# Cross-attention and a routed feed-forward layer on one core: token layout, the return of routed rows and the last down products changed

## The chip, the core and the metric

The kernel runs on one core of one Trainium2 chip. The metric is the device time of one execution in microseconds (us). Of the kernel before there are three timed runs.

## What is computed

Four batches of 512 tokens with 128 features pass through two residual blocks: cross-attention with 16 heads of 8 features over 77 context rows, and a feed-forward layer of eight experts with 512 hidden features, of which every token uses its best two.

```python
x = x + xattn(layernorm(x), ctx_768, ...)     # 16 heads, 77 keys, no mask
x_flat = layernorm(x).reshape(-1, 128)         # 2048 tokens
top_v, top_i = top_k(x_flat @ gate_w.T, 2)
probs = softmax(top_v)
for e in range(8):
    hidden = silu(x_flat @ wg[e].T) * (x_flat @ wu[e].T)
    acc += combine[e][:, None] * (hidden @ wd[e].T)
x = x + acc
```

## The kernel before, in words

The engines run programs of their own that meet at semaphores. SP (SyncE) issues most DMAs, POOL (GpSimd) the indirect ones and a few elementwise pieces, PE (TensorE) the matrix products, ACT (ScalarE) copies out of PSUM and activations, DVE (VectorE) the rest.

*Layout.* `xb` and `x2` hold a batch as 128 partitions by four token blocks t (`LT = 4`) by 128 features. Before, token 128 t + p of the batch stands in partition p, block t: the loads (`load_x`, L322) and the stores (L394) therefore move one row of 512 B for each partition and block.

*Attention and routing.* A list of steps (`steps`) that all engines walk does the attention of the four batches in a software pipeline. At its end each token's two experts are known, and POOL scatters the normalized rows by expert into DRAM (`xg`, `dispatch`, L481), two rows for each token. A row carries its probability and its return row, 2 x token + k, which the table `ret_row` (an iota, L436) gives.

*Expert tiles.* 39 tiles of 128 rows, c = 0 to 38 (`LAST` is 38), go through a pipeline (`step(t, c)` of every engine, called by `pipeline` up to c = 40). In step c, PE makes the gate and up products of tile c (L569 to L571), transposes the input of tile c + 1 (L574, into the PSUM bank `work[0]`), transposes the hidden values of tile c - 1 (L579) and makes the down product of tile c - 2: eight matmuls (L591) into the bank `work[1]`. DVE multiplies that by the probability into a slot of `ysb` (L880, L881, semaphore `s_y`), and POOL scatters the slot's rows to their return rows in DRAM (`yr`, L501, semaphores `s_ret`). Since there is one bank, the down product of a tile waits until DVE has read the one before it (`at_least(pe, s_y, t - 2)`). Steps 39 and 40 have no gate and up products: they are the drain.

*The end.* When all 39 returns have landed (L388), SP issues four loads, one for each batch (L390): 512 KB of `yr` into `yb`, as four rows of 1 KB for each partition. DVE adds them to `x2`, for each batch the first choices and then the second (two TENSOR_TENSOR of 128x512, L1037, both inputs in SBUF, each waiting for the one before through `s_fin`), and SP stores each batch as it is done (L394), in the order 0, 1, 2, 3.

Of the kernel before, what the change touches and what calls it, by code (L numbers as in the profile page):

```python
# [5 lines left out]
ALU = mybir.AluOpType  # L6
# [7 lines left out]
P = 128  # L14
B, L, D = 4, 512, 128
LT = L // P
NT = B * LT
# [4 lines left out]
E, I, TOPK = 8, 512, 2  # L22
# [22 lines left out]
PHASE_MAX = max(b - a for a, b in zip(PHASE_AT, PHASE_AT[1:]))  # L45
EULER = 2.718281828459045
YR = 4


def xattn_moe(nc, x, ctxT, wq, bq, stack, wk, wv, wo, bo, gateT, wgu, wd, low, out):  # L50
# [3 lines left out]
    with ExitStack() as ctx:  # L54
# [3 lines left out]
        def sem(name):  # L58
            return ctx.enter_context(nc.semaphore(name))
# [148 lines left out]
        s_ret = [sem(f"s_ret{n}") for n in range(YR)]  # L208
        s_ks3 = sem("s_ks3"); s_end = sem("s_end"); s_second = sem("s_second");
        s_yb = [sem(f"s_yb{n}") for n in range(B)]  # L210
        s_fin = sem("s_fin")

# [91 lines left out]
        def pipeline(eng, step):  # L306
# [3 lines left out]
            for t in range(STOP, LAST + 3):  # L310
                step(t, t)

        def at_least(eng, s, value):
            if not isinstance(value, int) or value > 0:
                eng.wait_ge(s, value)

        block = ctx.enter_context(nc.Block())

        @block.sync
        def _(sp):  # L320
            def load_x(b):
                sp.dma_start(xb[:, b], x[b].rearrange("(t p) d -> p t d", p=P)).then_inc(s_x[b], 16)  # L322

            def load_wgu(e):
                sp.dma_start(wgu_s[:, e % STAGED, :], wgu[e]).then_inc(s_wgu[e], 16)


            load_x(0)
            for dst, src in ((ctxT_s[0:C], ctxT[0:C]), (wk_s[0:C], wk[0:C])):
                sp.dma_start(dst, src).then_inc(s_wk, 16)  # L330
            for b in range(1, B):
                load_x(b)
            for e in range(STAGED):
                load_wgu(e)
            for b in range(B):
                sp.wait_ge(s_nm, b + 1)
                for n in range(2):
                    sp.dma_start(qs[b % 2][ROW_MAX + n:P:32, :, :].bitcast(F32),
                                 nmT[H * n:H * n + H, b % 2, :].bitcast(F32)).then_inc(s_nmd[b % 2], 16)
                if b == 0:  # L340
                    for e in range(E):
                        sp.dma_start(wd_s[:, e, :], wd[e]).then_inc(s_wd, 16)
                    sp.wait_ge(s_pad, 1)
                    sp.dma_start(xg[E * SPAN:E * SPAN + P * DUMMY, :].rearrange("(n p) w -> p n w", p=P),
                                 padrow[:, None, :].to_broadcast([P, DUMMY, ROWW])).then_inc(s_padw, 16)
                if b == 1:
                    for e in range(STAGED, E):
                        sp.wait_ge(s_wlo, e - STAGED + 1)
                        load_wgu(e)

            blocks = xg.rearrange("(n p) w -> n p w", p=P)

            def load(t, c):
                blk = sp.value_load(tile_block[0:1, bass.ds(t, 1)], min_val=0, max_val=E * SPAN // P + DUMMY - 1)

                at_least(sp, s_t, t - 1)
                at_least(sp, s_meta, t - 1)
                sp.dma_start(xt[:, c % 2, :],
                             blocks[bass.ds(blk, 1)].rearrange("a p w -> (a p) w")).then_inc(s_ld[c % 2], 16)

            def pads():
                sp.wait_ge(s_end, 1)
                for e in range(E):
                    at = sp.value_load(pad_at[0:1, e:e + 1], min_val=e * SPAN, max_val=e * SPAN + B * L)  # L364
                    sp.dma_start(xg[bass.ds(at, P), :], padrow[:]).then_inc(s_padw, 16)

            for t in range(FIRST):
                if t == PHASE_AT[0]:
                    sp.wait_ge(s_tab, 1)
                    sp.wait_ge(s_x2, 1)  # L370
                    for b in range(PHASE_BATCHES[0]):
                        sp.wait_ge(s_disp[b], 16 * LT * TOPK)
                elif t == PHASE_AT[1]:
                    sp.wait_ge(s_tab, 2)
                    sp.wait_ge(s_disp[2], 16 * LT * TOPK)
                elif t == PHASE_AT[2] - 5:
                    pads()
                elif t == PHASE_AT[2]:
                    sp.wait_ge(s_tab, 3)
                    sp.wait_ge(s_disp[3], 16 * LT * TOPK)  # L380
                    sp.wait_ge(s_padw, 16 * (E + 1))
                load(t, t)
            with sp.Fori(FIRST // 2, (TILES - 1) // 2) as i:
                for c in range(2):
                    load(2 * i + c, FIRST + c)
            load(LAST, LAST)
            for n in range(YR):
                sp.wait_ge(s_ret[n], 16 * ((TILES + YR - 1 - n) // YR))  # L388
            for b in range(B):
                sp.dma_start(yb[:, LT * b:LT * b + LT].rearrange("p t k d -> p t (k d)"),  # L390
                             yr[TOPK * L * b:TOPK * L * (b + 1), :].rearrange("(t p k) d -> p t (k d)", p=P, k=TOPK)).then_inc(s_yb[b], 16)
            for b in range(B):
                sp.wait_ge(s_fin, 2 * b + 2)
                sp.dma_start(out[b].rearrange("(t p) d -> p t d", p=P), x2[b]).then_inc(s_out, 16)  # L394
            sp.wait_ge(s_out, 16 * B)

        @block.gpsimd
        def _(pool):
# [28 lines left out]
            for j in range(2):  # L427
# [5 lines left out]
                      allow_small_or_imprecise_dtypes=True).then_inc(s_cst, 1)  # L433
            pool.iota(head[:], [[SPAN, E]], base=0, channel_multiplier=0,
                      allow_small_or_imprecise_dtypes=True).then_inc(s_cst, 1)
            pool.iota(ret_row[:], [[TOPK * P, NT], [1, TOPK]], base=0, channel_multiplier=TOPK,  # L436
                      allow_small_or_imprecise_dtypes=True).then_inc(s_cst, 1)
            rstd_1(1)
            pool.memset(padrow[:], 0.0).then_inc(s_pool, 1)
# [91 lines left out]
            for t in range(10, FIRST):  # L531
                step(t, t)
            pipeline(pool, step)

        @block.tensor
        def _(pe):
# [9 lines left out]
            def step(t, c):  # L546
# [34 lines left out]
                if c >= 2:  # L581
# [4 lines left out]
                    else:  # L586
                        down_e = expert[c - 2]
                    pe.wait_ge(s_hT, t - 1)
                    at_least(pe, s_y, t - 2)
                    for n in range(IC):  # L590
                        last = nc.tensor.matmul(work[1][:, 0:D], hT[:, c % 2, P * n:P * n + P],  # L591
                                                wd_s[:, bass.ds(down_e, 1), D * n:D * n + D].rearrange("p a n -> p (a n)"),
                                                start=(n == 0), stop=(n == IC - 1))
                    last.then_inc(s_d, 1)
# [119 lines left out]
        def _(act):  # L714
# [113 lines left out]
                    nc.scalar.activation(gexp[:], gap[:], ACT.Exp).then_inc(s_gexp, 1)  # L828

            pipeline(act, step)  # L830

        @block.vector
        def _(dve):
# [31 lines left out]
            def step(t, c):  # L865
# [9 lines left out]
                if c >= 2:  # L875
# [2 lines left out]
                    at_least(dve, s_ret[slot], 16 // YR * (t - 2 - slot))  # L878
                    dve.wait_ge(s_meta, t - 1)
                    V.tensor_copy(ridx[:, slot:slot + 1], meta[:, bass.ds(t - 2, 1), 1])  # L880
                    V.tensor_scalar(ysb[:, slot, :], work[1][:, 0:D], meta[:, bass.ds(t - 2, 1), 0], None, ALU.mult).then_inc(s_y, 1)  # L881
                if c + 1 <= LAST:
                    dve.wait_ge(s_ld[(c + 1) % 2], 8 * (t + 1 - (c + 1) % 2) + 16)
                    V.tensor_copy(meta[:, bass.ds(t + 1, 1), :].rearrange("p a w -> p (a w)"), xt[:, (c + 1) % 2, D:D + 2]).then_inc(s_meta, 1)
# [146 lines left out]
                        V.tensor_copy(pad_at[:], head[0:1, :]).then_inc(s_end, 1)  # L1031

            pipeline(dve, step)
            for b in range(B):
                dve.wait_ge(s_yb[b], 16)
                for k in range(TOPK):
                    V.tensor_tensor(x2[b], x2[b], yb[:, LT * b:LT * b + LT, k, :], ALU.add).then_inc(s_fin, 1)  # L1037
                    dve.wait_ge(s_fin, 2 * b + k + 1)


# ---- launch: one core. The host only lays the inputs out: transposes, heads grouped in quads.
# [51 lines left out]
```

## Time and profile before

| | |
|---|---|
| time, median of three runs | 288.05 us (286.11 to 289.06) |
| time of the profiled execution | 288.48 us |
| its span | 286.7 us |
| mean granted TensorE clock | 0.874 of full speed |
| busy: PE / DVE / ACT / POOL | 82% / 54% / 46% / 38% of the span |
| moved by DMA | 19.41 MB, mean 68 GB/s |

The span is the stretch from the first to the last record of the profiled execution; 1.78 us of its time lie around the span. In the chain that ended last, PE makes up 65%, but at the very end of the span PE does nothing: from about 271 us on, the page shows transfers and adds of DVE alone.

### The profile page before, as it was taken

What the parts mean: (1) busy time and instruction counts of PE and PEld (TensorE: products, weight loads), DVE (VectorE), ACT (ScalarE), POOL (GpSimd) and SP (SyncE); (2) the same over time, 40 slices, a digit from 0 to 9 for tenths busy, and PEclk for the clock granted to TensorE, in tenths of its full rate; (3) what the DMA queues carried; (4) which work ended last, traced back from release to release, by engine and by line L of the source; (5) the groups of instructions that cost most, each with busy time, mean ns of one, the idle gap of its engine ahead of it and who ended that gap; (6) DMA issues with size and microseconds to landing.
All of it is one profiled execution on the core that took longest, in us unless ns stands there. A gap on an engine that the chain in (4) does not pass through costs nothing.

```text
span 286.7 us, 5404 instructions
## 1 busy us (share of the span) xinstructions
PE 234.1 (82%) x1341; PEld 174.7 (61%) x1342; DVE 155.8 (54%) x592; ACT 131.6 (46%) x228; POOL 107.9 (38%) x129
## 2 busy tenths in 40 slices
PE   7667887978797997975899998499999999999600
PEld 6245542644374554433468987388888888888500
DVE  5769265544617653766566687144545454545215
ACT  3470566596343354484345544245454545454200
POOL 6227014363100723456073557624232424233410
PEclk9966897799688699599559999899999999999955
DMA  6900280043000110000121113311111111111048
GB/s 174 344 1 1 97 270 3 0 163 141 0 9 3 38 39 9 27 29 9 31 63 51 48 38 110 96 39 47 48 48 39 46 33 42 46 34 40 11 173 266
DMA packets 19835, 19.41 MB, mean 68 GB/s; under 512 B 2866, under 2 KB 16503, under 8 KB 19814
## 3 DMA queue, kind: packets, MB, share of 16 engines
q1 hardware_dynamic: 16704, 14.66, 16.1%
q0 software_dynamic: 2272, 4.24, 4.5%
q10 hardware_dynamic: 838, 0.25, 0.4%
q8 instruction: 10, 0.16, 0.2%
q14 instruction: 11, 0.09, 0.1%
HBM read 12.60 MB, written 6.73 MB: 67 GB/s over the span
## 4 chain that ended last, share of the span: by engine, by line
PE 65%; DVE 15%; issue 6%; DMA 3%; ACT 3%; SPq 3%; POOL 2%; POOLq 0%; ACTq 0%; DVEq 0%
PE work L591 12%; PE st L569 7%; PE opv L664 6%; PE st L570 6%; PE st L571 6%; PE opv L579 6%; PE st L654 5%; PE work L638 4%; DVE nmx L950 2%; PE work L672 2%; PE work L541 2%; PE work L574 2%; PE work L695 2%; DMA xs<-yr 1%; SPq L364 1%
## 5 line engine op out<-in xcount | busy, mean ns | idle before, releaser
L501 POOL DMA_INDIRECT yr<-xb,ridx x39 | 38.5, 986 | 68.0 <-DVE xb L881 66.6
L481 POOL DMA_INDIRECT xg<-xs,row x32 | 32.7, 1022 | 36.4 <-DVE row L1029 28.1
L732 ACT ACTIVATE qt<-st 128x512 f32<-128x512 f32 x39 | 23.4, 599 | 43.8 <-PE st L571 43.7
L591 PE MATMUL work<-wd_s,xnT 128*128 x312 | 42.3, 279 | 1.1 <-DVE xb L881 1.1
L591 PEld LDWEIGHTS work<-wd_s,xnT 128*128 128x128 f32 x312 | 38.8, 195 | 1.6 <-issue 1.6
L809 ACT ACTIVATE ex<-st 77x1024 f32<-77x1024 f32 x32 | 32.7, 1022 | 14.6 <-PE st L654 14.4
L950 DVE TENSOR_REDUCE nmx<-work 128x4 f32<-128x308 f32 x64 | 26.6, 472 | 19.4 <-PE work L638 19.3
L569 PE MATMUL st<-split,qs_odd 128*128 x78 | 35.2, 451 | 1.3 <-DVE qs_odd L869 1.3
L869 DVE TENSOR_TENSOR qs_odd<-work,qs_odd 128x128 fp32r<-128x128 f32 x39 | 11.3, 291 | 45.4 <-ACT qs_odd L736 45.4
L570 PE MATMUL st<-split,qs_odd 128*128 x78 | 31.6, 405 | 0.0
L571 PE MATMUL st<-split,qs_odd 128*128 x78 | 31.4, 402 | 0.0
L874 DVE TENSOR_TENSOR osb<-st,qt 128x512 f32<-128x512 f32 x39 | 26.6, 682 | 0.9 <-PE st L571 0.9
L744 ACT COPY xnT<-opv 128x512 f32<-128x512 f32 x39 | 22.9, 587 | 8.1 <-PE opv L579 8.1
L579 PE MATMUL opv<-ident,osb 128*128 128x128 f32 x156 | 23.9, 276 | 0.0
L664 PE MATMUL opv<-ex,vp 77*32 77x512 f32 x128 | 22.1, 771 | 0.0
L579 PEld LDWEIGHTS opv<-ident,osb 128*128 128x128 f32 x156 | 18.6, 142 | 3.5
L569 PEld LDWEIGHTS st<-split,qs_odd 128*128 128x128 f32 x78 | 15.4, 197 | 5.7 <-issue 3.5
L736 ACT CAST qs_odd<-work 128x128 fp32r<-128x128 f32 x39 | 10.4, 266 | 14.8 <-PE work L574 14.8
L571 PEld LDWEIGHTS st<-split,qs_odd 128*128 128x128 f32 x78 | 15.1, 193 | 3.4
L570 PEld LDWEIGHTS st<-split,qs_odd 128*128 128x128 f32 x78 | 15.3, 196 | 1.9
L423 POOL TENSOR_TENSOR rstd<-ve,negpow 128x4 f32<-128x4 f32 x4 | 4.1, 1025 | 28.1 <-DVE ve L851 28.1
L638 PE MATMUL work<-split 128*128 128x308 f32 x32 | 10.7, 450 | 4.5 <-DVE nmx L950 4.0
(166 smaller groups left out, 385.2 us busy)
## 6 DMA issues: line engine op xcount, KB each, us to landing
wgu_s<-wgu_dram SPq DMA_DIRECT2D x8, 512.0 KB, 5.4
xb<-xg SPq DMA_DIRECT2D x39, 65.0 KB, 1.8
wd_s<-wd_dram SPq DMA_DIRECT2D x8, 256.0 KB, 4.5
xs<-yr SPq DMA_DIRECT2D x4, 512.0 KB, 5.1
xb<-x_dram SPq DMA_DIRECT2D x4, 256.0 KB, 5.8
yr<-xb,ridx POOLq DMA_INDIRECT x39, 2.2
xg<-padrow SPq DMA_DIRECT2D x8, 65.0 KB
xg<-xs,row POOLq DMA_INDIRECT x32, 2.4
```

Of the source, the lines that this page charges most:

```text
L481: pool.indirect_dma_start(out=xg, out_offset=bass.IndirectOffsetOnAxis(ap=row[:, t, k:k + 1], axis=0), in_=xs[:, t, k, :], in_offset=None) ...
L501: pool.indirect_dma_start(out=yr, out_offset=bass.IndirectOffsetOnAxis(ap=ridx[:, slot:slot + 1], axis=0), in_=ysb[:, slot, :], in_offset= ...
L569: nc.tensor.matmul(st[:, 2 * n + c % 2, :], ehi[:, c % 2, :], whi_e, start=True, stop=False)
L570: nc.tensor.matmul(st[:, 2 * n + c % 2, :], ehi[:, c % 2, :], wlo_e, start=False, stop=False)
L571: nc.tensor.matmul(st[:, 2 * n + c % 2, :], elo[:, c % 2, :], whi_e, start=False, stop=True).then_inc(done, 1)
L579: last = nc.tensor.transpose(opv[:, P * n:P * n + P], hid[:, (c + 1) % 2, P * n:P * n + P], ident[:])
L591: last = nc.tensor.matmul(work[1][:, 0:D], hT[:, c % 2, P * n:P * n + P], wd_s[:, bass.ds(down_e, 1), D * n:D * n + D].rearrange("p a n -> ...
L664: last = nc.tensor.matmul(opv[32 * g:32 * g + 32, :], vp[:, b, i // 2, i % 2, g, :], ex[:, (2 * n + g // 2) % ER, g % 2, :], start=(i % 2 ...
L732: nc.scalar.activation(sg[:, c % 2, :], st[:, c % 2, :], ACT.Silu).then_inc(s_silu, 1)
L809: nc.scalar.activation(ex[:, n % ER], st[0:M, 2 * (n % 2):2 * (n % 2) + 2, :], ACT.Exp, scale=SCALE).then_inc(s_e, 1)
L874: V.tensor_tensor(hid[:, c % 2, :], st[:, 2 + c % 2, :], sg[:, c % 2, :], ALU.mult).then_inc(s_hid, 1)
L950: V.tensor_reduce(nmx[:, b % 2, lt, :, i], w[:, 0:G * M].rearrange("p (g m) -> p g m", g=G), X, ALU.max, negate=True).then_inc(s_mx, 1)
```

## The change

It has four parts.

1. *Token layout.* Partition p now holds the four neighbouring tokens 4p to 4p + 3 of a batch. Loads of x move 2 KB in one piece for each partition, the loads of `yr` 4 KB in one piece, the stores of half a batch 1 KB. The iota `ret_row` gives the return rows of the new layout.
2. *Return loads on two queues.* `load_y` is called for batches 0 and 2 on SP, and for 1 and 3 on ACT, which waits for the same `s_ret` semaphores.
3. *Adds on two engines by half batches.* `add_y` takes a batch as two halves of two token blocks, with two adds of 128x256 each. DVE does batches 0, 1 and 3, POOL does batch 2, each batch with a semaphore of its own. SP stores each half batch, still in the order of the batches.
4. *Down bank of the drain.* The down product of step 39 (tile 37) goes into `work[0]`, the one of step 40 (tile 38) into `work[1]`, and both wait for one `s_y` less (`t - 3`).

```diff
--- before.py
+++ after.py
@@ -45,6 +45,7 @@
 PHASE_MAX = max(b - a for a, b in zip(PHASE_AT, PHASE_AT[1:]))
 EULER = 2.718281828459045
 YR = 4
+HALVES = 2
 
 
 def xattn_moe(nc, x, ctxT, wq, bq, stack, wk, wv, wo, bo, gateT, wgu, wd, low, out):
@@ -208,7 +209,7 @@
         s_ret = [sem(f"s_ret{n}") for n in range(YR)]
         s_ks3 = sem("s_ks3"); s_end = sem("s_end"); s_second = sem("s_second");
         s_yb = [sem(f"s_yb{n}") for n in range(B)]
-        s_fin = sem("s_fin")
+        s_fin = [sem(f"s_fin{b}") for b in range(B)]
 
 
 
@@ -310,16 +311,31 @@
             for t in range(STOP, LAST + 3):
                 step(t, t)
 
+        def down_bank(c):
+            return work[0] if c == LAST + 1 else work[1]
+
         def at_least(eng, s, value):
             if not isinstance(value, int) or value > 0:
                 eng.wait_ge(s, value)
 
+        def load_y(eng, b):
+            eng.dma_start(yb[:, LT * b:LT * b + LT].rearrange("p t k d -> p (t k d)"),
+                          yr[TOPK * L * b:TOPK * L * (b + 1), :].rearrange("(p t k) d -> p (t k d)", p=P, k=TOPK)).then_inc(s_yb[b], 16)
+
+        def add_y(eng, b):
+            eng.wait_ge(s_yb[b], 16)
+            for n in range(HALVES):
+                ts = slice(LT // HALVES * n, LT // HALVES * n + LT // HALVES)
+                for k in range(TOPK):
+                    eng.tensor_tensor(x2[b][:, ts], x2[b][:, ts], yb[:, LT * b:LT * b + LT, k, :][:, ts], ALU.add).then_inc(s_fin[b], 1)
+                    eng.wait_ge(s_fin[b], 2 * n + k + 1)
+
         block = ctx.enter_context(nc.Block())
 
         @block.sync
         def _(sp):
             def load_x(b):
-                sp.dma_start(xb[:, b], x[b].rearrange("(t p) d -> p t d", p=P)).then_inc(s_x[b], 16)
+                sp.dma_start(xb[:, b], x[b].rearrange("(p t) d -> p t d", p=P)).then_inc(s_x[b], 16)
 
             def load_wgu(e):
                 sp.dma_start(wgu_s[:, e % STAGED, :], wgu[e]).then_inc(s_wgu[e], 16)
@@ -386,13 +402,14 @@
             load(LAST, LAST)
             for n in range(YR):
                 sp.wait_ge(s_ret[n], 16 * ((TILES + YR - 1 - n) // YR))
+            for b in (0, 2):
+                load_y(sp, b)
             for b in range(B):
-                sp.dma_start(yb[:, LT * b:LT * b + LT].rearrange("p t k d -> p t (k d)"),
-                             yr[TOPK * L * b:TOPK * L * (b + 1), :].rearrange("(t p k) d -> p t (k d)", p=P, k=TOPK)).then_inc(s_yb[b], 16)
-            for b in range(B):
-                sp.wait_ge(s_fin, 2 * b + 2)
-                sp.dma_start(out[b].rearrange("(t p) d -> p t d", p=P), x2[b]).then_inc(s_out, 16)
-            sp.wait_ge(s_out, 16 * B)
+                for n in range(HALVES):
+                    sp.wait_ge(s_fin[b], 2 * n + 2)
+                    sp.dma_start(out[b].rearrange("(p t) d -> p t d", p=P)[:, LT // HALVES * n:LT // HALVES * n + LT // HALVES],
+                                 x2[b][:, LT // HALVES * n:LT // HALVES * n + LT // HALVES]).then_inc(s_out, 16)
+            sp.wait_ge(s_out, 16 * HALVES * B)
 
         @block.gpsimd
         def _(pool):
@@ -433,7 +450,7 @@
                       allow_small_or_imprecise_dtypes=True).then_inc(s_cst, 1)
             pool.iota(head[:], [[SPAN, E]], base=0, channel_multiplier=0,
                       allow_small_or_imprecise_dtypes=True).then_inc(s_cst, 1)
-            pool.iota(ret_row[:], [[TOPK * P, NT], [1, TOPK]], base=0, channel_multiplier=TOPK,
+            pool.iota(ret_row[:].rearrange("p (b t) k -> p b t k", b=B), [[TOPK * L, B], [TOPK, LT], [1, TOPK]], base=0, channel_multiplier=TOPK * LT,
                       allow_small_or_imprecise_dtypes=True).then_inc(s_cst, 1)
             rstd_1(1)
             pool.memset(padrow[:], 0.0).then_inc(s_pool, 1)
@@ -531,6 +548,7 @@
             for t in range(10, FIRST):
                 step(t, t)
             pipeline(pool, step)
+            add_y(pool, 2)
 
         @block.tensor
         def _(pe):
@@ -586,9 +604,9 @@
                     else:
                         down_e = expert[c - 2]
                     pe.wait_ge(s_hT, t - 1)
-                    at_least(pe, s_y, t - 2)
+                    at_least(pe, s_y, t - 3 if c > LAST else t - 2)
                     for n in range(IC):
-                        last = nc.tensor.matmul(work[1][:, 0:D], hT[:, c % 2, P * n:P * n + P],
+                        last = nc.tensor.matmul(down_bank(c)[:, 0:D], hT[:, c % 2, P * n:P * n + P],
                                                 wd_s[:, bass.ds(down_e, 1), D * n:D * n + D].rearrange("p a n -> p (a n)"),
                                                 start=(n == 0), stop=(n == IC - 1))
                     last.then_inc(s_d, 1)
@@ -828,6 +846,10 @@
                     nc.scalar.activation(gexp[:], gap[:], ACT.Exp).then_inc(s_gexp, 1)
 
             pipeline(act, step)
+            for n in range(YR):
+                act.wait_ge(s_ret[n], 16 * ((TILES + YR - 1 - n) // YR))
+            for b in (1, 3):
+                load_y(act, b)
 
         @block.vector
         def _(dve):
@@ -878,7 +900,7 @@
                     at_least(dve, s_ret[slot], 16 // YR * (t - 2 - slot))
                     dve.wait_ge(s_meta, t - 1)
                     V.tensor_copy(ridx[:, slot:slot + 1], meta[:, bass.ds(t - 2, 1), 1])
-                    V.tensor_scalar(ysb[:, slot, :], work[1][:, 0:D], meta[:, bass.ds(t - 2, 1), 0], None, ALU.mult).then_inc(s_y, 1)
+                    V.tensor_scalar(ysb[:, slot, :], down_bank(c)[:, 0:D], meta[:, bass.ds(t - 2, 1), 0], None, ALU.mult).then_inc(s_y, 1)
                 if c + 1 <= LAST:
                     dve.wait_ge(s_ld[(c + 1) % 2], 8 * (t + 1 - (c + 1) % 2) + 16)
                     V.tensor_copy(meta[:, bass.ds(t + 1, 1), :].rearrange("p a w -> p (a w)"), xt[:, (c + 1) % 2, D:D + 2]).then_inc(s_meta, 1)
@@ -1031,11 +1053,8 @@
                         V.tensor_copy(pad_at[:], head[0:1, :]).then_inc(s_end, 1)
 
             pipeline(dve, step)
-            for b in range(B):
-                dve.wait_ge(s_yb[b], 16)
-                for k in range(TOPK):
-                    V.tensor_tensor(x2[b], x2[b], yb[:, LT * b:LT * b + LT, k, :], ALU.add).then_inc(s_fin, 1)
-                    dve.wait_ge(s_fin, 2 * b + k + 1)
+            for b in (0, 1, 3):
+                add_y(dve, b)
 
 
 # ---- launch: one core. The host only lays the inputs out: transposes, heads grouped in quads.
```

The end of SP's program before (the file's last rows; `xs<-yr` is the load into `yb`):

```order
L358 DMA xb<-xg 128x130
L390 DMA xs<-yr 128x4x256 [waits s_ret2,s_ret3,s_ret1,s_ret0]
L390 DMA xs<-yr 128x4x256 x3
L394 DMA out_dram<-x_even 128x4x128 [waits s_fin]
L394 DMA out_dram<-xb 128x4x128 [waits s_fin]
L394 DMA out_dram<-x_even 128x4x128 [waits s_fin]
L394 DMA out_dram<-xb 128x4x128 [waits s_fin]
L54 UNCONDITIONAL_BRANCH [waits s_out]
```

and after:

```order
L374 DMA xb<-xg 128x130
L322 DMA xs<-yr 128x1024 [waits s_ret2,s_ret3,s_ret1,s_ret0]
L322 DMA xs<-yr 128x1024
L410 DMA out_dram<-x_even 128x256 [waits s_fin0] x2
L410 DMA out_dram<-xb 128x256 [waits s_fin1] x2
L410 DMA out_dram<-x_even 128x256 [waits s_fin2] x2
L410 DMA out_dram<-xb 128x256 [waits s_fin3] x2
L55 UNCONDITIONAL_BRANCH [waits s_out]
```

Two of the four loads have left SP for the end of ACT's program, and four stores of 128x4x128 have become eight of 128x256, two to a batch.

The end of DVE's program before, from the last scaled tile on (L881; `x_even` and `xb` are the two places of `x2`):

```order
L881 TENSOR_SCALAR xb<-work,meta 128x128
L1037 TENSOR_TENSOR x_even<-x_even,xs 128x512 [waits s_yb0]
L1037 TENSOR_TENSOR x_even<-x_even,xs 128x512 [waits s_fin]
L1037 TENSOR_TENSOR xb<-xb,xs 128x512 [waits s_yb1,s_fin]
L1037 TENSOR_TENSOR xb<-xb,xs 128x512 [waits s_fin]
L1037 TENSOR_TENSOR x_even<-x_even,xs 128x512 [waits s_yb2,s_fin]
L1037 TENSOR_TENSOR x_even<-x_even,xs 128x512 [waits s_fin]
L1037 TENSOR_TENSOR xb<-xb,xs 128x512 [waits s_yb3,s_fin]
L1037 TENSOR_TENSOR xb<-xb,xs 128x512 [waits s_fin]
L54 UNCONDITIONAL_BRANCH [waits s_fin]
```

and after:

```order
L903 TENSOR_SCALAR xb<-work,meta 128x128
L330 TENSOR_TENSOR x_even<-x_even,xs 128x256 [waits s_yb0]
L330 TENSOR_TENSOR x_even<-x_even,xs 128x256 [waits s_fin0] x3
L330 TENSOR_TENSOR xb<-xb,xs 128x256 [waits s_yb1,s_fin0]
L330 TENSOR_TENSOR xb<-xb,xs 128x256 [waits s_fin1] x3
L330 TENSOR_TENSOR xb<-xb,xs 128x256 [waits s_yb3,s_fin1]
L330 TENSOR_TENSOR xb<-xb,xs 128x256 [waits s_fin3] x3
L55 UNCONDITIONAL_BRANCH [waits s_fin3]
```

Eight adds of 512 elements have become twelve of 256; batch 2 is gone from DVE. It stands at the end of POOL's program, where before its last row was the return of the last three tiles:

```order
L518 DMA yr<-xb,ridx 4224x128 [waits s_y]
L308 REGISTER_ALU
L308 COMPARE_AND_BRANCH
L518 DMA yr<-xb,ridx 4224x128 [waits s_y] x3
L330 TENSOR_TENSOR x_even<-x_even,xs 128x256 [waits s_yb2]
L330 TENSOR_TENSOR x_even<-x_even,xs 128x256 [waits s_fin2] x3
L55 UNCONDITIONAL_BRANCH [waits s_fin2]
```

The adds of POOL come behind its last three indirect DMAs, and wait for `s_yb2` alone.

## Rows read from the trace of the kernel before

**Rows 1.** The page: its first line.

```profile
span 286.7 us, 5404 instructions
```

**Rows 2.** Chain in order of time, 266 to 287 us: start, duration, what.

```profile
266.10 0.89 PE work L591 x8
...
267.50 0.43 issue
267.93 1.17 PE work L591 x8
...
269.78 1.17 PE work L591 x8
...
272.15 2.12 DMA yr<-xb,ridx
...
274.41 3.80 DMA xs<-yr
...
283.31 0.69 DVE xb L1037
```

**Rows 3.** Timeline from 267 us: start, duration, engine, line, [idle before <-releaser].

```profile
267.10 0.34 DVE L881 TENSOR_SCALAR xb<-work,meta 128x128 f32<-128x128 f32 x1
...
267.54 0.59 ACT L744 COPY xnT<-opv 128x512 f32<-128x512 f32 x1 [0.81 <-PE opv L579]
...
271.05 0.34 DVE L881 TENSOR_SCALAR xb<-work,meta 128x128 f32<-128x128 f32 x1
...
272.15 0.98 POOL L501 DMA_INDIRECT yr<-xb,ridx  x1 [0.87 <-DVE xb L881]
```

**Rows 4.** Timeline of POOL at 159 us: a returned tile that was ready.

```profile
159.58 1.06 POOL L501 DMA_INDIRECT yr<-xb,ridx  x1 [0.48 <-issue]
```

**Rows 5.** Single lines, to landing: y load L390, wgu load L325 (40:80), last store L394.

```profile
L390 SPq DMA_DIRECT2D xs<-yr x4: 391/504/507, 274.4 to 275.9; - x4
DMA to landing us min/median/max: 3.8/5.1/6.4
...
L325 SPq DMA_DIRECT2D wgu_s<-wgu_dram x4: 328/331/443, 57.9 to 67.2; - x4
DMA to landing us min/median/max: 3.0/3.1/3.3
...
DMA to landing us min/median/max: 2.3/2.3/2.3
```

**Rows 6.** Windows: busy time of five engines, PEclk, DMA share, GB/s.

```profile
277.00:278.00 1.00, 0.00 (x0) 0.00 (x0) 0.00 (x0) 0.00 (x0) 0.00 (x0) 0.50 1.08 383
59.00:60.00 1.00, 0.43 (x2) 0.34 (x3) 0.00 (x0) 1.00 (x4) 1.00 (x1) 1.00 0.95 373
```

**Rows 7.** Groups of instructions by form, DVE and POOL.

```profile
L1037 DVE TENSOR_TENSOR x_even<-x_even,xs 128x512 f32<-128x512 f32 x4 | 2.8, 692 | 6.9 <-DMA xs<-yr 6.8
...
L471 POOL TENSOR_TENSOR split<-wgu_s,split 128x1024 fp32r<-128x1024 f32 x4 | 9.4, 2355 | 6.5 <-ACT split L724 6.5
L467 POOL TENSOR_TENSOR xb<-xb,bo_s 128x512 f32<-128x512 f32 x4 | 5.0, 1269 | 3.3 <-DVE xs L857 3.2
```

**Rows 8.** Timelines of DVE and POOL at 130, 40 and 45 us.

```profile
130.94 1.22 DVE L863 TENSOR_TENSOR split<-wgu_s,split 128x1024 fp32r<-128x1024 f32 x1
...
131.11 1.95 POOL L477 TENSOR_TENSOR rstd<-ve,negpow 128x4 f32<-128x4 f32 x1 [4.75 <-DVE ve L979]
...
40.20 1.03 POOL L423 TENSOR_TENSOR rstd<-ve,negpow 128x4 f32<-128x4 f32 x1 [12.69 <-DVE ve L851]
...
45.13 2.35 POOL L471 TENSOR_TENSOR split<-wgu_s,split 128x1024 fp32r<-128x1024 f32 x1 [1.09 <-ACT split L724]
...
47.16 0.87 DVE L945 TENSOR_TENSOR qlo<-qt,qhi 128x512 fp32r<-128x512 f32 x1 [3.53 <-ACT qt L797]
```

**Rows 9.** Timeline of DVE at the start, and the x loads (L322) to landing.

```profile
3.23 3.74 DVE L914 MEMSET split<- 128x924 f32 x4
...
DMA to landing us min/median/max: 2.8/5.8/6.5
```

## The prediction

> **What bounds the kernel now.** I read the page first, then the chain of waits in order of time, because three of the four parts touch only the last 20 us. The reader is to see there that the end is a plain sequence [rows 2]. PE ends the hidden transposes of tile 38 at 267.50, waits 0.43 us, makes the down product of tile 37 from 267.93, waits again, and makes that of tile 38 from 269.78 to 270.95. Then come DVE's scaling, ending at 271.39, the last indirect DMA of POOL at 272.15 [rows 3], its landing 2.12 us later, the return loads from 274.41, the adds until 284.00, the last store. I call 274.41 the point t, since everything behind it moves with it: the span ends at 286.7 [rows 1], t + 12.29.
>
> Behind t the view of the loads' landings says who limits. The first load lands after 3.8 us, the last, issued 1.5 us later, after 6.4 us, so at t + 7.9 [rows 5]; the DMA engines are full at 383 GB/s [rows 6]. DVE starts at t + 3.82 and needs 8 adds of 0.692 us [rows 7]; it ends at t + 9.59, that is 0.72 us for each with its wait, so 0.03 us of wait. Loads (1.37 us a batch at 383 GB/s) and adds (1.45 us a batch) run nearly in step, and neither alone can be shortened to much profit. The last store was issued at 284.03 and took 2.3 us, and the span ends 0.37 us after it landed.
>
> **Part 1, layout.** The x loads become 2 KB pieces. The first landed 2.8 us after an issue at 0.8 us, but DVE, which reads it, sets memory to zero until 6.97 us [rows 9]: gain nothing, and a load slower by up to 3 us would still be hidden. Tiles, experts and counts by batch stay, so the 39 steps cost what they cost. The scatter writes the same 512 B rows elsewhere: I count zero, since its landing is waited for only four tiles later. For the return loads the nearest row is the weight load, 512 KB in pieces of 4 KB: issued in 0.33 us instead of 0.50, landed in 3.0 us instead of 3.8 [rows 5], at 373 GB/s and so no faster once it flows [rows 6]. That makes 1.4 us of transfer and 1.6 us fixed for a batch.
>
> **Part 4, the drain's bank.** Tile 37's down product waits for DVE's read at 267.44 (267.10 + 0.34) [rows 3] though its input is older; with a bank of its own it starts at 267.50. The stretch of 1.17 us becomes 0.9 to 1.0 when no idle time precedes it: tile 36's took 0.89 [rows 2]. I take 0.95, so it ends at 268.45. Tile 38's product needs the copy of ACT, ready at 268.13 (267.54 + 0.59) [rows 3], so it follows at once and ends at 269.4 instead of 270.95. DVE then needs 0.45 us: 269.85 instead of 271.39, a gain of 1.55. POOL cannot follow all the way. Tile 37's scaling ends at 268.9; with the 0.76 us that lie between a scaling and its DMA (271.39 to 272.15 [rows 3]) POOL starts at 269.65 and is busy 0.98. A return that was ready started 0.48 us behind the instruction before it [rows 4], so the last one starts at 271.05 instead of 272.15. Gain 1.1 us; bounds 0 (the bank was not what it waited for) and 1.55. t moves to 273.3.
>
> **Part 2, two queues.** Both queues begin at t. If they share the engines evenly, two batches cross together: 0 and 1 land at 1.6 + 2 x 1.4 = t + 4.4, and 2 and 3 at 1.6 + 4 x 1.4 = t + 7.2. Before, they landed at 3.8, about 5.2 and 6.5, and 7.9. The first is later, the last 0.7 us earlier. Bounds: batch 0 at 3.0 and 4.4. The DMA page of the Trainium skill (DMA: Bandwidth & Descriptors, "Issuing engines are not separate DMA queues") says that a second issuer saves only the sequencer's issue time; by that rule the last landing gains 0.5 to 1 us here and no bandwidth, which is what my sum has.
>
> **Part 3, the adds.** An add of half a batch on DVE: the difference between 1024 elements at 1.22 us [rows 8] and 512 at 0.692 [rows 7] gives 0.16 fixed and 0.43 for 256, with its wait 0.46. Twelve of them are 5.5 us, no less than the eight before (5.8). On POOL, 1024 elements with two inputs take 2.355 and 512 take 1.269 us [rows 7], so 256 take 0.18 + 0.54 = 0.72, four of them 3.0 with waits. So POOL's quarter of the work takes more than half as long as DVE's three quarters.
>
> And they are not independent. At 130.94 DVE ran an add with two SBUF inputs until 132.16. POOL's power, 1.03 us when alone, was issued at 131.11 and took 1.95, ending 0.90 behind DVE's end. The other way round, DVE's subtraction of 512 at 47.16, 0.69 when alone, took 0.87 and ended 0.55 behind the end (47.48) of a POOL instruction with two SBUF inputs [rows 8]. Each held the other up, with 0.13 or 0.14 us of overlap at the edges. The adds of both engines have two SBUF inputs, so I let them alternate: POOL then adds 0.72 - 0.13 = 0.59 and DVE 0.43 - 0.15 = 0.28, a pair 0.87.
>
> The sum behind t: DVE starts at 4.4 and has done seven adds at 7.57, while POOL waits from 7.2. Four pairs end at 11.05, DVE's last add at 11.5. The stores of batch 3 stand in SP's queue behind those of batch 2, which is done at 10.8: no loss here. The last store of 128 KB takes between the 2.3 us of 256 KB [rows 5] and about 1.7; I take 1.8. End: 11.55 + 1.8 + 0.37 = t + 13.7, so 1.4 us more than 12.29. If nothing contended, POOL would end at 10.2, three stores would follow at 0.37 each, and the end would be t + 13.2, still 0.9 more. If each blocked the other in full (pair 1.15), it would be t + 14.8.
>
> The SBUF page of the Trainium skill (SBUF — State Buffer, "Who interferes with whom") has a rule against this change: a VectorE instruction with two SBUF inputs contends with a GpSimd instruction that reads SBUF, and the later one waits for the whole of the other. The trace agrees that each waits, but less its edges of 0.13; by the page's full wait the end is the t + 14.8 above.
>
> **Sum.** -1.1 + 1.4 = +0.3 us on 288.48, so 288.8 for the profiled execution, which was itself 0.4 above the median; on the median that is 288.05 + 0.3, rounded to 288.4.
>
> **The rivals.**
> - *The queues serve SP first and POOL is hidden* (22%). Batch 2 then lands at 4.4 and POOL is done with it before 8.5; batches 1 and 3 land at 5.8 and 7.2, DVE ends near 9.4, the last store at t + 11.6. With 1.1 from the drain: -1.8, 286.3. For it speaks that SP is ready at the same moment; against it that nothing in these rows shows one queue preferred.
> - *POOL starves* (18%), the slower one. DVE asks again 0.03 us after each add; if it wins each time, POOL starts behind DVE's last add at 9.9 and ends at 12.9, and three stores queue behind it: t + 15.85, +3.55 - 1.1 = +2.45, 290.5. With full alternate blocking (t + 14.8) it is +1.4, 289.5. It decides from the point where POOL's batch ends later than DVE's last. POOL's 1.95 shows that it can wait for a whole instruction; that it lost several in a row is not shown.
> - *The drain's bank is not what the product waited for* (10%). The read of the expert's number or the copy of ACT may set the start instead; then only +1.4 is left, 289.5. For it: PE restarted 0.49 us after DVE's end at 267.44, but 0.25 after that at 269.53.
>
> **How the numbers follow.** The forecast has 50%. Its own range, with 0 to 1.55 for the drain and 0.9 to 2.5 for the end, is 287.4 to 290.5; the first rival reaches 286.3, and the three runs of before spread by 3 us, so the range is 285.7 to 290.4. One per cent is 2.9 us, about what a measurement of this kernel can tell from no change. Faster by more needs all of rival one and another 1.1 us: 9%. Slower by more needs a starved POOL and no gain in the drain: 8%. Within: 83%.
>
> **What would show it.** Right: no idle time ahead of the products of tiles 37 and 38; return loads issued 1.1 us earlier; batches 0 and 1 landing together near 4.4 us; adds of POOL longer than 0.72 us and some of DVE over 0.43; the last add 11 to 12 us behind the first load. Wrong: POOL's adds at 0.7 us beside DVE's, or its batch done before DVE's last; the last store issued before t + 10. Any change ahead of 265 us would be against all of this.

## The result, and the profile after

The changed kernel takes 292.47 us (median of 26 runs, 288.61 to 295.94), the kernel before 288.38 us (26 runs). The ratio is 1.0129, with a 95% interval from 1.0094 to 1.0164: slower by 1.3%, outside the predicted range (285.7 to 290.4) and on the side to which 8% was given. The ratio is taken over the faster, undisturbed runs of each kernel; the medians of all runs lie 1.4% apart. The profiled execution took 293.02 us.

The page of the changed kernel, its first line and the busy times of the engines:

```profile
span 291.3 us, 5418 instructions
PE 233.6 (80%) x1341; PEld 173.8 (60%) x1342; DVE 157.1 (54%) x596; ACT 131.9 (45%) x228; POOL 111.1 (38%) x133
```

The span is 4.6 us longer than before [rows 1]. The chain of waits in order of time, from PE's last transposes on (it answers to [rows 2]):

```profile
267.71 0.50 PE opv L597 x4
268.22 0.44 issue
268.65 1.17 PE work L609 x8
...
272.30 2.13 DMA yr<-xb,ridx
...
274.57 4.47 DMA xs<-yr
...
281.82 0.86 DVE xb L330
...
285.75 0.43 DVE xb L330
```

The timeline of the same stretch (start, duration, engine, line):

```profile
268.65 2.05 PE L609 MATMUL work<-wd_s,xnT 128*128 x16 [0.44 <-DVE xb L903]
...
272.30 0.98 POOL L518 DMA_INDIRECT yr<-xb,ridx  x1 [0.31 <-issue]
274.57 0.81 SPq L322 DMA_DIRECT2D xs<-yr  x2
274.58 0.84 ACTq L322 DMA_DIRECT2D xs<-yr  x2
279.06 1.80 DVE L330 TENSOR_TENSOR x_even<-x_even,xs 128x256 f32<-128x256 f32 x4 [7.91 <-DMA xs<-yr]
...
280.90 5.28 DVE L330 TENSOR_TENSOR xb<-xb,xs 128x256 f32<-128x256 f32 x8
281.67 3.31 POOL L330 TENSOR_TENSOR x_even<-x_even,xs 128x256 f32<-128x256 f32 x4 [8.39 <-DMA xs<-yr]
```

I call the start of the first return load t again: 274.57. From the hidden transposes of tile 38 to t it is 6.36 us (274.57 - 268.21), where before it was 6.91 (274.41 - 267.50): the drain gained 0.55 us, half of the 1.1 forecast. Batch 0 is ready at t + 4.5, batch 2 at t + 7.1, DVE's last add ends at t + 11.6. Behind t all is as forecast up to here. But DVE's last add ends at 286.18 (285.75 + 0.43), and the span at 291.3. The stores do not fill that time. Here they are, all eight (duration of the issue in ns, minimum, median and maximum, then the first and the last start), and what they took to land:

```profile
L410 SPq DMA_DIRECT2D out_dram<-x_even x4: 332/343/433, 280.0 to 285.0; - x4
L410 SPq DMA_DIRECT2D out_dram<-xb x4: 332/332/430, 281.8 to 286.2; - x4
DMA to landing us min/median/max: 1.7/1.7/2.1
```

The last was issued at 286.2 and landed 1.7 us later, at 287.9. What is left is 3.4 us at the very end, where the kernel before has 0.37. Windows of that stretch show no engine at work, and no DMA from 288 us on (columns as in [rows 6]):

```profile
287.00:288.00 1.00, 0.00 (x0) 0.00 (x0) 0.00 (x0) 0.00 (x0) 0.00 (x0) 0.50 0.39 131
288.00:289.00 1.00, 0.00 (x0) 0.00 (x0) 0.00 (x0) 0.00 (x0) 0.00 (x0) 0.50 0.00 0
```

The view of the block's closing line (L55; L54 in the kernel before) names what is left; `POOLq` and `SPq` are the instruction queues of POOL and SP. First the changed kernel, then the kernel before:

```profile
L55 POOLq DRAIN  x1: 5876/5876/5876, 285.2 to 285.2; - x1
...
L55 SPq DRAIN  x1: 13/13/13, 288.1 to 288.1; - x1
L55 SPq EVENT_SEMAPHORE  x1: 17/17/17, 291.2 to 291.2; - x1
```

```profile
L54 POOLq DRAIN  x1: 7085/7085/7085, 271.9 to 271.9; - x1
...
L54 SPq DRAIN  x1: 13/13/13, 286.5 to 286.5; - x1
L54 SPq EVENT_SEMAPHORE  x1: 17/17/17, 286.7 to 286.7; - x1
```

Each engine closes with a DRAIN and a meeting at semaphores. SP's takes 13 ns. POOL's starts at 285.2, behind its last add, and takes 5.876 us, to 291.1; the program ends there. Before, its record began at 271.9, it was over at 279.0, and nobody waited for it: SP came to its own DRAIN 7.5 us later. That record is longer, 7.085 us, because it begins while the last return DMA is still to come; from the end of that DMA (272.15 + 0.98 [rows 3]) to 279.0 it is again 5.9 us. Busy times leave the DRAIN out, so POOL looks idle in either profile.

### The profile page after: what moved, and what is told of

Same layout as the page of the kernel before. It is cut to its first block, busy times and chain, and to the rows that moved or that the text cites. A ratio compares the mean times of both kernels' runs of the same rounds, so it can differ in the third digit from the quotient of the medians.

```text
span 291.3 us, 5418 instructions
## 1 busy us (share of the span) xinstructions
PE 233.6 (80%) x1341; PEld 173.8 (60%) x1342; DVE 157.1 (54%) x596; ACT 131.9 (45%) x228; POOL 111.1 (38%) x133
## 4 chain that ended last, share of the span: by engine, by line
PE 63%; DVE 17%; issue 7%; ACT 3%; DMA 3%; SPq 3%; POOL 2%; ACTq 0%; POOLq 0%; DVEq 0%
PE work L609 11%; PE st L587 7%; PE st L588 6%; PE st L589 6%; PE opv L597 6%; PE opv L682 6%; PE st L672 4%; PE work L656 4%; DVE nmx L972 3%; PE work L559 2%; DVE xb L330 2%; PE work L592 2%; DMA xs<-yr 2%; PE work L641 1%; PE work L713 1%
## 5 line engine op out<-in xcount | busy, mean ns | idle before, releaser
L891 DVE TENSOR_TENSOR qs_odd<-work,qs_odd 128x128 fp32r<-128x128 f32 x39 | 11.3, 291 | 45.7 <-ACT qs_odd L754 45.7
L682 PE MATMUL opv<-ex,vp 77*32 77x512 f32 x128 | 21.3, 744 | 0.0
L754 ACT CAST qs_odd<-work 128x128 fp32r<-128x128 f32 x39 | 10.4, 266 | 15.2 <-PE work L592 15.2
```

The costliest lines, as they stand in the source:

```text
L682: last = nc.tensor.matmul(opv[32 * g:32 * g + 32, :], vp[:, b, i // 2, i % 2, g, :], ex[:, (2 * n + g // 2) % ER, g % 2, :], start=(i % 2 ...
```

## The experiments

The theory formed from these rows: POOL's DRAIN has a length of its own, counted from where POOL's program ends, and four adds at that place moved it to the end of the span. Rivals: contention of DVE and POOL, and a slower body.

**POOL's adds moved to DVE** (on the changed kernel):

```diff
-            add_y(pool, 2)
...
-            for b in (0, 1, 3):
+            for b in range(B):
                 add_y(dve, b)
```


> The changed kernel with batch 2's four half adds on DVE too (order 0, 1, 2, 3), nothing on POOL at the end. Theory (POOL's closing DRAIN): the DRAIN starts right behind POOL's last return DMA, near 273 us, ends near 279 us and holds nobody up; the span ends about 0.4 us behind the last store's landing, some 14.0 us behind the first return load (DVE: 16 adds of 0.46 us from 4.5 on), 2.7 us less than the 16.7 of the changed kernel; time about 1.003 to 1.005 of before. Rival (contention of DVE and POOL is the cost): the DRAIN stays invisible, DVE's last add comes clearly earlier than the 11.6 us behind the first load of the changed kernel. Rival (the body got slower, the end is not the cause): the ratio stays near 1.013.

Ratio 0.9966 (0.9924 to 1.0008). The span ends 14.3 us behind the first load (288.1 - 273.80), DVE's last add at 12.2. DVE ends later than in the changed kernel and the span earlier by 2.4 us, which no contention explains. POOL's DRAIN is over at 278.4 (270.9 + 7.478) and holds nobody up. The ratio is lower than the 1.003 to 1.005 expected, a miss for which the end has no explanation; the medians of all runs are 289.16 and 289.18 us.

**One late memset, and one late wait** (on the kernel before):

```diff
             pipeline(pool, step)
+            pool.wait_ge(s_fin, 2 * B)
+            pool.memset(tiny[:], 0.0)
```


> The kernel before with one memset of 128x1 on POOL that waits for DVE's last add. No contention, no other change. Theory: POOL's DRAIN starts behind the memset, at 284.3 instead of 271.9, takes about 5.9 us and ends the span near 290.2 instead of 286.7: +3.4 us, ratio 1.012. Rival (POOL's part cost through contention or through late stores): a memset of 0.1 us costs nothing, ratio 1.000, span ends 0.4 us behind the last store's landing.

> The kernel before with only a wait on POOL for DVE's last add at the end of POOL's program, and no instruction behind it. If DRAIN has a length of its own from when POOL's program reaches it: as with the memset, +3.4 us. If DRAIN waits until 5.9 us have passed since the last work that POOL did (its indirect DMAs): it is over at once, and the time is that of before.

The second has the wait alone. Both ratios rise, to 1.0085 (1.0059 to 1.0112) and 1.0083 (1.0035 to 1.0132), less than the 1.012 expected. The closing line, with the memset and with the wait alone:

```profile
L54 POOLq DRAIN  x1: 6005/6005/6005, 284.2 to 284.2; - x1
...
L54 SPq DRAIN  x1: 13/13/13, 286.7 to 286.7; - x1
```

```profile
L54 POOLq DRAIN  x1: 5876/5876/5876, 285.1 to 285.1; - x1
...
L54 SPq DRAIN  x1: 13/13/13, 287.4 to 287.4; - x1
```

Either span ends 15.9 us behind its first load, 3.6 more than before, though no add, load or store was touched. With the wait alone POOL has done nothing since its last DMA, which began 12 us earlier, and the DRAIN still takes 5.876 us: it is work that begins when the program reaches it, not a time that must have passed.

**The same memset, early.** It waits for `s_fin` 2 in place of 8.

> The kernel before with the same memset of 128x1 on POOL, waiting for the adds of batch 0 instead of the last add. Theory: DRAIN starts 5.4 us behind the first return load and ends at 11.4, before the last store's landing at 11.9: no cost, the span ends 12.3 us behind the first load as before, ratio 1.000. Rival (any instruction on POOL behind its return DMAs costs): +3 us as with the late memset.

```profile
L54 POOLq DRAIN  x1: 6003/6003/6003, 283.8 to 283.8; - x1
...
L54 SPq DRAIN  x1: 13/13/13, 290.6 to 290.6; - x1
```

The DRAIN starts at 283.8, 5.3 us behind the first load, and is over at 289.8, 0.8 us before SP's; the span ends 12.4 us behind the load, as before. The ratio, 1.0108 (0.9834 to 1.0382), decides nothing: the four runs of this kernel lie between 288.5 and 293.3.

**POOL takes batch 0 in place of batch 2** (on the changed kernel).

```diff
-            add_y(pool, 2)
+            add_y(pool, 0)
...
-            for b in (0, 1, 3):
+            for b in (1, 2, 3):
```


> The changed kernel with POOL taking batch 0 in place of batch 2 (DVE: 1, 2, 3). The same four adds on POOL, the same contention, only earlier. Theory: POOL ends near 8.2 us behind the first return load, its DRAIN near 14.1; the last store lands near 13.6, so the span ends near 14.1, 2.6 us less than in the changed kernel; ratio 1.003 to 1.006. Rival (adds on POOL cost by contention, wherever they stand): no gain, 16.7 us and 1.013.

> The changed kernel as it is, beside runs of the kernel before on the same chip. Theory: the closing DRAIN of POOL ends the span again about 6.1 us behind POOL's last add, some 16.7 us behind the first return load; ratio 1.009 to 1.013. If the ratio is 1.013 and the end explains 1.3% alone, nothing is left for the body; if the place of tile 38's hidden transposes is later than in the kernel before by 0.5 us or more again, the body has a part of its own.

```profile
L55 POOLq DRAIN  x1: 5876/5876/5876, 284.0 to 284.0; - x1
...
L55 SPq DRAIN  x1: 13/13/13, 289.7 to 289.7; - x1
```

With batch 0 on POOL the span ends 14.1 us behind the first load (290.1 - 275.98), as expected, and POOL's DRAIN is over at 289.9, only 0.2 us behind SP's; ratio 1.006 (1.0028 to 1.0092). The changed kernel beside it ends at 16.8 (291.8 - 275.03). The same adds under the same contention cost 2.7 us less because they stand early. In time, the medians of all twelve runs are 290.95 us with batch 0 on POOL and 293.87 for the changed kernel, 2.9 us apart, against 288.36 for the kernel before. The changed kernel's ratio here, 1.0031 (0.9978 to 1.0084), misses the 1.009 to 1.013 expected on the low side, while the two medians just given lie 1.9% apart. Its hidden transposes of tile 38 end at 268.68, 1.2 us later than in the kernel before, which by the words of the expectation speaks for a part of the body; the section on the prediction comes back to it.

**Where the length comes from.** Four small kernels load x, store it unchanged and leave out the whole computation; POOL makes 0, 1, 16 or 48 indirect DMAs of 128 rows, each waited for, and a memset.

```python
for n in range(16):
    pool.indirect_dma_start(out=yr, out_offset=..., in_=xb[:, 0, 0, :]).then_inc(s_d, 16)
    pool.wait_ge(s_d, 16 * n + 16)
pool.memset(small[:], 0.0)
```


> A small kernel that leaves the whole computation out: x is loaded and stored unchanged, POOL makes an iota and, behind the load, one memset; no indirect DMA. Is the closing DRAIN long by itself? If it belongs to every program with work on POOL, it takes 5.88 us here too; if it belongs to the indirect DMAs, it takes well under 1 us.

> The same small kernel with one indirect DMA of 128 rows ahead of the memset, waited for. If the length comes from indirect DMAs, DRAIN takes about 5.9 us (if it doesn't depend on their number) or little (if it grows with the 71 of the full kernel); if it is always there, 5.88 us as without.

> The small kernel (x loaded and stored unchanged, all computation left out) with 16 indirect DMAs. If DRAIN grows by the same amount with each indirect DMA of the program ((5.88 - 0.18) / 71 = 0.080 us): 0.18 + 16 x 0.080 = 1.47 us. If the length comes from something else in the full kernel: about 0.3 us.

> The small kernel with 48 indirect DMAs. By the same count: 0.18 + 48 x 0.080 = 4.0 us; otherwise about 0.3 us.

POOL's DRAIN on the closing line, with 0, 1, 16 and 48:

```profile
L52 POOLq DRAIN  x1: 183/183/183, 6.6 to 6.6; - x1
```

```profile
L52 POOLq DRAIN  x1: 274/274/274, 9.9 to 9.9; - x1
```

```profile
L52 POOLq DRAIN  x1: 1508/1508/1508, 46.9 to 46.9; - x1
```

```profile
L52 POOLq DRAIN  x1: 4127/4127/4127, 127.1 to 127.1; - x1
```

From 16 to 48 it is (4.127 - 1.508) / 32 = 0.082 us for each. By that the full kernel's 71 (39 returns and 32 dispatches) would make 0.18 + 71 x 0.082 = 6.0 us; 5.88 is measured. All these DMAs move 128 rows, so the runs can't tell a length for each DMA from one for each row.

**A DRAIN ahead of the adds, and none at the close** (both on the changed kernel):

```diff
+            pool.drain()
             add_y(pool, 2)
```
```diff
-        block = ctx.enter_context(nc.Block())
+        block = ctx.enter_context(nc.Block(no_gpsimd_drain=True))
```


> The changed kernel with one more DRAIN on POOL, between its last return DMA and its adds, where it waits 8 us for batch 2 anyway. If DRAIN works off something that every indirect DMA leaves behind: the first takes about 5.9 us, ends near 279.2, ahead of batch 2's landing, and the closing one takes 0.2 us: span end at 13.7 us behind the first load. If its length depends on the program and not on what is left: two DRAINs of 5.9 us, the span ends at 16.7 as in the changed kernel.

> The changed kernel with its block closed without POOL's DRAIN (all of POOL's DMAs are waited for by semaphore already). Theory: the span ends 0.4 us behind the last store's landing, 13.7 us behind the first return load as the prediction's sum had it, 3.0 us less than the changed kernel; ratio 1.002 to 1.003. If anything else made the changed kernel slower, the ratio stays above 1.006.

The inserted DRAIN (L551) and the closing one:

```profile
L551 POOLq DRAIN  x1: 7473/7473/7473, 270.4 to 270.4; - x1
```

```profile
L55 POOLq DRAIN  x1: 43/43/43, 284.0 to 284.0; - x1
...
L55 SPq DRAIN  x1: 13/13/13, 286.9 to 286.9; - x1
```

The first one stands behind the last return DMA and is over at 277.9, 5.9 us behind the end of that DMA (271.02 + 0.98) and in time that POOL waits anyway; the closing one is down to 43 ns. With no DMA between the two DRAINs, the length is worked off once. The span ends 13.8 us behind the first load, and 14.0 without POOL's closing DRAIN, close to the 13.7 of the prediction's sum. So the length is gone from the end in either trace. The ratios are another matter: 1.0138 (1.0027 to 1.0249) and 1.0099 (1.0013 to 1.0185), higher than the 1.002 to 1.003 expected and above the 1.006 that was to speak for a further cause. The medians of all runs, 290.27 and 290.65 us against 288.56, would give 1.006 and 1.007. What that leaves open is said below.

**Part 4 alone** (on the kernel before): only the bank and the count of `s_y`.

```diff
-                    at_least(pe, s_y, t - 2)
+                    at_least(pe, s_y, t - 3 if c > LAST else t - 2)
```


> The kernel before with part 4 alone (tile 37's down product in the other bank). Theory (the read of the expert's number in PE's queue sets the start of tile 37's product): PE still sits idle 0.44 us ahead of it, tile 38's product follows it at once, the last return DMA comes 0.5 to 0.6 us earlier than 5.2 us behind the end of tile 38's hidden transposes at 267.50 (272.15 - 267.50 = 4.65 before, 4.1 now), ratio 0.998. Rival (my prediction's step): no idle time ahead of tile 37's product and 1.1 us gained, 3.55 us, ratio 0.996.

```profile
266.78 0.63 PE L582 MATMUL opv<-ident,osb 128*128 128x128 f32 x4
...
267.69 2.05 PE L594 MATMUL work<-wd_s,xnT 128*128 x16 [0.28 <-DVE xb L884]
...
271.33 0.98 POOL L504 DMA_INDIRECT yr<-xb,ridx  x1 [0.30 <-issue]
```

Tile 37's product still waits (0.28 us, and 0.28 in the late memset's kernel too, which has the old bank: 0.44 or 0.28 comes with neither). Tile 38's follows at once (x16). The last return DMA starts 3.92 us behind the transposes, against 4.49 with the old bank and the same 0.28: 0.57 us gained. Ratio 0.9977 (0.9933 to 1.002). The traces name what tile 37 waits for. The changed kernel:

```profile
L601 PEldq TENSOR_LOAD <-tile_expert x2: 338/348/358, 265.0 to 267.6; - x2
L601 PEldq FUSED_REGOPS  x2: 151/154/156, 265.4 to 268.0; - x2
L601 PEldq SEQ_ASSERT  x2: 18/18/18, 265.6 to 268.4; - x2
```

and the kernel before, whose row the prediction did not look at:

```profile
L583 PEldq SEQ_ASSERT  x2: 18/18/18, 264.9 to 267.6; - x2
```

The read of the expert's number stands in PE's queue behind the wait for tile 38's hidden values, is issued at 267.6 and ends with its check at 268.4; the product starts at 268.65. Before, the check stood at 267.6, behind DVE's read at 267.44, and the product started at 267.93.

**Part 1 alone, twice** (on the kernel before: loads, return rows and stores in the new layout):

> The kernel before with part 1 alone (token layout, for loads, return rows and stores), one queue, full adds on DVE. Theory: the first return load lands after 3.0 us instead of 3.8, DVE stays a little ahead of the loads and ends 8.8 us behind the first load instead of 9.6; the last store lands after 2.0 to 2.3; the span ends 11.3 us behind the first load instead of 12.3; ratio 0.9965. Rival (the body is slower with the new order of rows): the hidden transposes of tile 38 come later by 0.5 us or more.

> Part 1 alone once more, for the landings of its return loads: in the first look the third landed 7.8 us behind the first issue and DVE stood idle 1.56 us for it. If that belongs to the layout with stores of 256 KB between, it shows again; if it was chance, the third lands near 5.9 to 6.5 us and the span ends 12.0 us or less behind the first load.

Ratio 1.0009 (0.9957 to 1.006). Both traces go against my expectation:

```profile
277.98 1.42 DVE L1037 TENSOR_TENSOR x_even<-x_even,xs 128x512 f32<-128x512 f32 x2 [6.44 <-DMA xs<-yr]
...
282.41 1.42 DVE L1037 TENSOR_TENSOR x_even<-x_even,xs 128x512 f32<-128x512 f32 x2 [1.56 <-DMA xs<-yr]
```

```profile
277.20 1.42 DVE L1037 TENSOR_TENSOR x_even<-x_even,xs 128x512 f32<-128x512 f32 x2 [6.50 <-DMA xs<-yr]
...
281.13 1.42 DVE L1037 TENSOR_TENSOR x_even<-x_even,xs 128x512 f32<-128x512 f32 x2 [1.06 <-DMA xs<-yr]
```

The first load lands after 3.4 us, not 3.0, and DVE then idles 1.56 and 1.06 us for the third, which needs 7.8 and 7.4 us. The spans end 13.1 and 12.7 us behind the load: no gain, but a loss of 0.4 to 0.8.

**The version that the readings point to:** new layout, the other bank, the number read before the wait, one queue, all adds on DVE, only the last batch in halves.

```diff
+                if isinstance(t, int) and STOP <= c < STOP + 2:
+                    down_e = pe.value_load(tile_expert[0:1, t - 2:t - 1], min_val=0, max_val=E - 1)
                 if 1 <= c <= LAST + 1:
                     pe.wait_ge(s_hid, t)
```


> The version that the readings point to: the kernel before with the new layout, the other bank for tile 37, the expert's number read ahead of the wait for the hidden values, all loads on SP, all adds on DVE, the last batch alone in halves. Theory: no idle time ahead of tile 37's product; last return DMA 3.7 us behind the transposes of tile 38 instead of 4.65; loads land 3.0, 4.4, 5.8, 7.2 us behind the first issue, DVE ends at 9.2, the span at 11.3 to 11.5 instead of 12.3; together 1.8 us less, ratio 0.994.

```profile
266.85 0.63 PE L587 MATMUL opv<-ident,osb 128*128 128x128 f32 x4
...
267.31 2.08 PE L599 MATMUL work<-wd_s,xnT 128*128 x16
...
270.85 0.98 POOL L507 DMA_INDIRECT yr<-xb,ridx  x1 [0.30 <-issue]
273.12 1.76 SPq L393 DMA_DIRECT2D xs<-yr  x4
...
281.11 1.80 DVE L1052 TENSOR_TENSOR xb<-xb,xs 128x256 f32<-128x256 f32 x4
```

All idle time ahead of tile 37's product is gone. The last return DMA starts 3.4 us behind the transposes, where 3.7 was expected and 4.65 stood before, and t stands 5.65 us behind them instead of 6.91. So the read was what tile 37 waited for: against the 4.49 and 4.65 us of the old bank, bank and read together gain 1.1 to 1.3 us, the bank alone 0.57. The end of the span is at t + 12.0, where 11.3 to 11.5 was expected. The ratio is 0.9979 (0.9947 to 1.001), a miss against the 0.994 expected: better than the changed kernel, and not told apart from the kernel before.

## Why the prediction was wrong, by its own steps

*What held.* The landings on two queues: 4.4 and 7.2 forecast, 4.5 and 7.1 measured, though with some luck: they lie 2.63 us apart (7.10 - 4.47), 1.3 us a batch where 1.4 was taken, with 1.8 us ahead of them where 1.6 was taken. The mutual blocking of DVE's and POOL's adds: a pair was put at 0.87 us; where both are at work the chain shows 0.84 to 0.86 for each of DVE's, and POOL's four take 3.31 us. DVE's last add: 11.5 forecast, 11.6 measured. The landing of the last store: 13.35 and 13.3. The rival of a starved POOL did not happen: the engines took turns, and its batch was done at t + 10.4. The rival of a preferred queue did not either. The 8% for slower by more were given for a starved POOL and a drain without gain; neither came, and the time went there for a cause that no rival named.

*The term that failed.* "End: 11.55 + 1.8 + 0.37." I carried 0.37 us over from the kernel before as the time between the last landing and the end of the span. It measured 3.4 us. I had asked of the adds on POOL what they take and what they block, but not what stands behind them in POOL's own program: a DRAIN of 5.9 us, which in the kernel before had ended 7.5 us before anybody needed it. The trace of before had the row, 7.085 us long; no term of my sum looked for it. The 3.0 us between the two are two thirds of the 4.6 by which the span grew.

*The term that was too large.* The bank was to give 1.1 us and gave 0.55 in the changed kernel, 0.57 alone. The step "with a bank of its own it starts at 267.50" was wrong, because the read of the expert's number sets that start; so the third rival was half right, and its sign stood in my own rows: PE restarted 0.49 us after DVE's end for tile 37 and 0.25 for tile 38. The product of tile 37 also kept its 1.17 us where I took 0.95. The other half, tile 38's product right behind, came as forecast.

*A term that was too favourable.* The layout was to bring the first return load on one queue from 3.8 us to 3.0. Alone it took 3.4, and the third landed after 7.8 and 7.4 us, where in the kernel before it had landed by 6.7 at the latest (DVE's add of it at 281.14 did not wait). That the loads run "no faster" once they flow was wrong too: in the changed kernel they reach 426 GB/s, where 373 was taken.

*The sum.* In the two profiles: 0.7 us in the body, -0.55 in the drain, +1.4 up to the last landing, +3.0 at the close, together 4.6. The 0.7 is no effect that I can show, nor are the 1.2 of the changed kernel's second profile: in the five profiles that have the old token layout, the transposes of tile 38 end at 267.41 to 271.77 us, with a median of 267.81; in the nine with the new one, at 266.97 to 269.78, with a median of 267.80. The other three add to 3.9 us, and the ratio of 1.0129 is 3.7. Two slips in my own sums, 269.65 + 0.98 + 0.48 = 271.11 and not 271.05, 4.4 + 7 x 0.46 = 7.62 and not 7.57, are too small to matter.

*What stays open.* The two kernels whose DRAIN was taken off the end should stand at +1.1 us or 1.004; their intervals hold that, but their middles are 1.010 and 1.014, while the one with all adds on DVE came out at 0.997. Kernels whose body is that of the kernel before miss the sum of their ends as much: the late memset and the late wait cost 3.6 us in their traces, which is 1.012, and came out at 1.008; the early memset cost nothing in its trace and came out at 1.011. So a further part of some 0.5% ahead of the end is neither shown nor excluded. What is shown is the 3 us at the close. Why the third return load is late in the layout alone, and not in the last version with the same loads, is open too.

## What to carry to other kernels

Before work is put behind the last instruction of an engine, read what that engine still has to do to close, and when it is done now: a closing step that ends 7.5 us early is not free, it has 7.5 us of room. On POOL that step grew with the indirect DMAs of the program, so either let POOL's program end early, or place a DRAIN where POOL waits anyway. And when an engine is idle ahead of an instruction, look at the register reads in its queue as well as at the semaphore that came last.

## What was not expected of the hardware

- POOL's DRAIN took 0.18 us with no indirect DMA, 0.27 with 1, 1.51 with 16, 4.13 with 48 and 5.88 with 71, though every one of these DMAs had landed; with 71 the last had begun 12 us earlier (the late wait). A second DRAIN behind the first took 0.04.
- A read of one number from SBUF into a PE register, with its check, stood 0.8 us in the queue and left PE idle 0.28 to 0.44 us.
- Return loads in pieces of 4 KB on two queues moved up to 426 GB/s in one microsecond, those of 4 KB on one queue (part 1 alone) 406, those of 1 KB on one queue 387; and yet the first batch came 0.7 us later than before, and 1.1 later than on one queue with 4 KB, because two cross together:

```profile
277.00:278.00 1.00, 0.00 (x0) 0.00 (x0) 0.00 (x0) 0.00 (x0) 0.00 (x0) 0.50 1.02 422
279.00:280.00 1.00, 0.00 (x0) 0.00 (x0) 0.87 (x3) 0.00 (x0) 0.00 (x0) 0.50 1.05 426
```
